# Nine raw slots and three split pairs in the space of seven and four

**Profiler page.** How to read it: one execution, slowest core, us unless ns; L and a number is a source line. 1 busy time by engine, 2 the same in 40 slices (tenths; PEclk the granted TensorE clock), 3 DMA queues, 4 the chain that set the end, 5 groups by cost and what they waited for, 6 DMA issues and landing times.

```text
span 305.2 us, 2923 instructions; the slowest of 8 cores (299.9 to 305.2 us)
## 1 busy us (share of the span) xinstructions
PE 246.2 (81%) x1070; PEld 172.0 (56%) x1070; DVE 220.3 (72%) x200; ACT 203.8 (67%) x207; POOL 16.6 (5%) x32
## 2 busy tenths in 40 slices
PE   0008996739989997789997899988999998777974
PEld 0004442228758886558874688866866554435763
DVE  3242643586978973888779897887988788779981
ACT  2456832254698884676979769678787676759741
POOL 8300000030000000000000000000000000000320
PEclk9999999966999999999999999999999999999979
DMA  7999999999999999999999999998999999999901
GB/s 223 294 341 332 349 328 332 331 326 338 336 347 334 338 340 336 351 335 337 299 345 343 348 347 340 339 348 282 289 319 344 336 335 341 307 329 345 286 7 34
DMA packets 14213, 95.44 MB, mean 313 GB/s; under 512 B 1768, under 2 KB 1784, under 8 KB 3320
## 3 DMA queue, kind: packets, MB, share of 16 engines
q1 hardware_dynamic: 13984, 95.23, 93.8%
q10 hardware_dynamic: 152, 0.02, 0.1%
q0 software_dynamic: 64, 0.01, 0.0%
HBM read 95.00 MB, written 0.26 MB: 312 GB/s over the span
## 4 chain that ended last, share of the span: by engine, by line
DMA 57%; DVE 17%; PE 12%; ACT 8%; issue 3%; POOLq 1%; SPq 1%; ACTq 0%
DMA raw<-qkv_pieces 24%; DMA raw<-ctx_pieces 18%; DMA raw<-ow_pieces 15%; DVE w L645 12%; ACT w L368 7%; PE ps L932 6%; PE ps L899 2%; PE ps L906 2%; POOLq L96 1%; PE ps L863 1%; DVE aw L652 1%; ACT ctx_space L349 1%; DVE xT L629 0%; PE ps L880 0%; PE ps L961 0%
## 5 line engine op out<-in xcount | busy, mean ns | idle before, releaser
L645 DVE TENSOR_TENSOR w<-raw,w 128x2048 fp32r<-128x2048 f32 (+1 forms) x72 | 160.8, 2244 | 35.4 <-ACT w L368 35.2
L368 ACT ACTIVATE w<-raw 128x2048 fp32r<-128x2048 f32 (+1 forms) x72 | 134.1, 1877 | 37.1 <-DMA raw<-qkv_pieces 23.0
L899 PE MATMUL ps<-w,xT 128*128 128x512 f32 x256 | 68.0, 408 | 1.1 <-issue 0.6
L932 PE MATMUL ps<-w,xT 128*128 128x512 f32 x192 | 53.0, 416 | 12.1 <-DVE w L645 10.6
L899 PEld LDWEIGHTS ps<-w,xT 128*128 128x128 f32 x256 | 49.6, 199 | 11.4 <-issue 1.6
L932 PEld LDWEIGHTS ps<-w,xT 128*128 128x128 f32 x192 | 35.0, 194 | 26.3 <-DVE w L645 16.6
L906 PE MATMUL ps<-w,xT 128*128 128x512 f32 x128 | 36.4, 406 | 0.4 <-DVE w L645 0.2
L349 ACT ACTIVATE ctx_space<-raw,quant,inv_s 128x2048 uint8<-128x2048 f32 x8 | 16.8, 2094 | 25.1 <-DMA raw<-ctx_pieces 22.5
L906 PEld LDWEIGHTS ps<-w,xT 128*128 128x128 f32 x128 | 25.0, 199 | 7.0 <-DVE w L645 2.1
L932 PE MATMUL ps<-w,att 128*128 128x512 f32 x96 | 25.4, 404 | 3.4 <-DVE w L645 3.1
L932 PEld LDWEIGHTS ps<-w,att 128*128 128x128 f32 x96 | 17.2, 188 | 12.8 <-DVE w L645 5.7
(11 more groups left out here) (134 smaller groups left out, 191.5 us busy)
## 6 DMA issues: line engine op xcount, KB each, us to landing
raw<-qkv_pieces SPq DMA_DIRECT2D x48, 1024.0 KB, 17.3
raw<-ctx_pieces SPq DMA_DIRECT2D x15, 1024.0 KB, 17.6
raw<-ow_pieces SPq DMA_DIRECT2D x15, 1024.0 KB, 9.5
raw<-base_pieces SPq DMA_DIRECT2D x6, 1024.0 KB, 9.5
raw<-base_pieces SPq DMA_DIRECT2D x4, 512.0 KB, 8.9
ctx_space<-aw_pieces SPq DMA_DIRECT2D x2, 544.0 KB, 14.8
x<-x_in SPq DMA_DIRECT2D x1, 1024.0 KB, 5.3
raw<-ctx_pieces SPq DMA_DIRECT2D x2, 512.0 KB, 9.4
```

The lines of the kernel that those rows point to most:

```text
L368: act.activation(w[:, i % SLOTS, 0, part], raw[:, slot, part], ACT.Copy).then_inc(w_hi_ready, 1)
L645: dve.tensor_tensor(w[:, i % SLOTS, 1, part], raw[:, slot, part], w[:, i % SLOTS, 0, part].bitcast(fp32), ALU.subtract).then_inc(w_ready, 1)
L899: pe.matmul(rows, lhs(j * KP + k, part), w[:, slot, 0, columns(k)], start=opens and j == 0 and k == 0 and part == 0, stop=False)
L932: ins = pe.matmul(ps[:, BANK[s, c], :], lhs(j * KP + k), w[:, i % SLOTS, part, columns(k)], start=opens and k == 0, stop=closes and k == K ...
```

**Timings so far.**

| what | value |
|---|---|
| median of 3 runs (lowest, highest) | 304.68 us (304.3, 306.52) |
| profiled execution: its own time, its span | 306.98 us, 305.2 us |
| busy: PE, VectorE, ScalarE, GpSimd | 246.2, 220.3, 203.8, 16.6 us |
| moved by DMA | 95.44 MB, mean 313 GB/s |
| DMA queue of the weights | 93.8% of 16 engines' span |
| split, ScalarE (line 368) x72, mean | 1877 ns |
| split, VectorE (line 645) x72, mean | 2244 ns |
| chain that ended last | DMA 57%, VectorE 17%, PE 12%, ScalarE 8% |
| issue to landing of a 1 MB piece, median: qkv, o, b | 17.3, 9.5, 9.5 us |

**Reference program.**

```python
x = x + fake_quant(layernorm(x)) @ fake_quant(ctx_4096)          # [2,128,2048] @ [2,2048,2048]
qkv = layernorm(x) @ qkvw + qkvb                                  # 2048 x 6144, 32 heads of 64
x = x + softmax(q @ k.T / 8) @ v @ ow + ob                        # ow 2048 x 2048
n = layernorm(x)
h = n @ A.T                                                       # 8 experts of rank 16
combine = top-2 of softmax(n @ W_router.T), normalised
x = x + n @ W_base.T + b_base + ((h * combine) @ B.T) * 2
```

**Patch.** The raw ring grows from 7 to 9 slots and the pairs of split halves shrink from 4 to 3, in the same space. The copy of h's parts on ScalarE (`store_h_parts`) moves from behind the split of base piece 3 to behind that of base piece 2. Where `w` is indexed or `w_used` awaited, SLOTS becomes W_SLOTS; SLOTS stays 4 for the quantised context.

```diff
-RING = 7
+RING = 9
 SLOTS = 4
+W_SLOTS = 3
 FLIGHT = 3
...
-        w = sb("w", [P, SLOTS, 2, PIECE], f32r)
+        w = sb("w", [P, W_SLOTS, 2, PIECE], f32r)
...
             def split(i):
 
                 slot, count = weight_ring(i)
                 part = HALVES[1] if i in HURRY else slice(0, PIECE)
-                if i >= SLOTS:
-
-                    act.wait_ge(w_used, i - SLOTS + 1)
+                if i >= W_SLOTS:
+
+                    act.wait_ge(w_used, i - W_SLOTS + 1)
                 act.wait_ge(raw_in[slot], count)
-                act.activation(w[:, i % SLOTS, 0, part], raw[:, slot, part], ACT.Copy).then_inc(w_hi_ready, 1)
+                act.activation(w[:, i % W_SLOTS, 0, part], raw[:, slot, part], ACT.Copy).then_inc(w_hi_ready, 1)
...
+                if i == first_b + 2:
+                    store_h_parts()
                 if i == first_b + 3:
-                    store_h_parts()
                     load_table(ACT.Exp)
 
                     act.wait_ge(route_arg, 1)
...
             def three_products(i, lhs, rows, opens=True, before_low=None):
 
                 s, c, j = ORDER[i]
-                slot = i % SLOTS
+                slot = i % W_SLOTS
```

More of the change, by code:

```diff
@@ L354, in split_first_half @@
                 slot, _ = weight_ring(i)
-                act.wait_ge(w_used, i - SLOTS + 1)
+                act.wait_ge(w_used, i - W_SLOTS + 1)
                 act.wait_ge(half_in[HURRY[i]], 16)
-                act.activation(w[:, i % SLOTS, 0, HALVES[0]], raw[:, slot, HALVES[0]], ACT.Copy).then_inc(half_hi_ready, 1)
+                act.activation(w[:, i % W_SLOTS, 0, HALVES[0]], raw[:, slot, HALVES[0]], ACT.Copy).then_inc(half_hi_ready, 1)
             def split(i):
@@ L636, in split_first_half @@
                 dve.wait_ge(half_hi_ready, HURRY[i] + 1)
-                dve.tensor_tensor(w[:, i % SLOTS, 1, HALVES[0]], raw[:, slot, HALVES[0]],
-                                  w[:, i % SLOTS, 0, HALVES[0]].bitcast(fp32), ALU.subtract).then_inc(half_ready, 1)
+                dve.tensor_tensor(w[:, i % W_SLOTS, 1, HALVES[0]], raw[:, slot, HALVES[0]],
+                                  w[:, i % W_SLOTS, 0, HALVES[0]].bitcast(fp32), ALU.subtract).then_inc(half_ready, 1)
             def split(i):
@@ L644, in split @@
                 dve.wait_ge(w_hi_ready, i + 1)
-                dve.tensor_tensor(w[:, i % SLOTS, 1, part], raw[:, slot, part], w[:, i % SLOTS, 0, part].bitcast(fp32),
+                dve.tensor_tensor(w[:, i % W_SLOTS, 1, part], raw[:, slot, part], w[:, i % W_SLOTS, 0, part].bitcast(fp32),
                                   ALU.subtract).then_inc(w_ready, 1)
@@ L931, in own_pass @@
                     for k in steps:
-                        ins = pe.matmul(ps[:, BANK[s, c], :], lhs(j * KP + k), w[:, i % SLOTS, part, columns(k)],
+                        ins = pe.matmul(ps[:, BANK[s, c], :], lhs(j * KP + k), w[:, i % W_SLOTS, part, columns(k)],
                                         start=opens and k == 0, stop=closes and k == KP - 1)
```

**Estimate beforehand.** It took the kernel as bound by its weight stream where the ring acts, with the last stage on the path to the end: 304.7 + 2.8 = 307.5 us, less 0.3 for the deeper ring, 307.2 us, range 304.8 to 309.0.

**After the run.** The edit cost 2.3% of the run time.

The changed kernel takes 311.89 us (median of 4 runs, 311.16 to 312.3) against 304.49 us before (the median of four runs by now): the ratio is 1.0226, with a 95% interval of 1.0188 to 1.0264. The prediction was 307.2 us and a range up to 309.0: the direction holds, the size is under half, and a time over 1% slower had a chance of 0.37 where within 1% had 0.55.

The account below looks back on a forecast made before the run.

Parts of the forecast that it names:

- the way of the delay: Base stage: ScalarE's split of base piece 3 waits for PE, delaying VectorE, routing, GpSimd and the end by 2.8 us.
- The ring wins nothing: Weight stream, 200 to 220 us: two more raw slots could win at most the 1.8 us gap, and weren't expected to.
- credited 0.3 us: Whole kernel: 0.3 us taken off the forecast for small gains of the deeper ring, 307.5 to 307.2 us.
- The split of base piece 3 waits for PE's second low pass, and GpSimd starts 2.8 us later: Base stage: split starts at 284.1 us, not near 279.7; GpSimd starts at 290.0 us, not 287.21.
- The 0.3 us that the prediction hoped for from the earlier copy: Fold of h on PE: storing h's parts earlier lets it start perhaps 0.3 us sooner, 284.1 us for 284.4.
- GpSimd's 4.51 us stays what it was: Behind the routing: GpSimd's operation keeps its 4.51 us, starting at 290.0 us in place of 287.21.
- Behind GpSimd PE's passes keep their price: End of kernel: PE has only the remaining base passes behind GpSimd, so just the 2.8 us delay reaches the end.

**Why the prediction got the direction and missed the size.**

The cause of the loss is three pairs of halves together with the order of ScalarE's and VectorE's work: the split of base piece 3 waits for PE to give a pair back, and the routing of the experts, which PE's last passes need, stands behind that split. Three pairs with the ring left at seven slots took 311.96 us, as slow as the whole change (311.89); nine slots and three pairs with the routing ahead of the split took 305.89 us, ratio 1.0038. The copy of h's parts, which three pairs force ahead of the split, has a smaller share: moved by itself, with four pairs and seven slots, it cost 0.78% (0.39 to 1.17%).

The prediction had the way of the delay right. The steps that failed are two prices behind it, both read on one core that wasn't like the others: that GpSimd's weighting of h lasts 4.51 us before and after, and that PE's passes behind it keep their price.

- **The ring wins nothing.** Held in the main. The prediction took a DMA stream that is busy nearly throughout (shares of 1.00 and 0.91 before) for one that two more slots can't speed up, and credited 0.3 us. The median landing of a qkv piece grew from 17.3 to 23.2 us with two more pieces asked for and no higher rate (338 GB/s against 343 from 180 to 200 us): the pieces wait in the queue. The last whole o piece was there 1.2 us earlier on the slowest core, but with three pairs and seven slots the last layer norm came 0.7 us earlier still than with nine (271.9 against 272.6 us, median of the cores), so not even the 0.3 is shown.
- **The split of base piece 3 waits for PE's second low pass, and GpSimd starts 2.8 us later.** The mechanism held: ScalarE was idle 3.20 us ahead of that split until PE's passes ended. On the core that was read the size held too: counted from the end of PE's low-rank products, from which h comes, GpSimd's weighting started 6.6 us behind before, and after the change 9.6 us behind on every core, 3.0 us later. The 0.3 us that the prediction hoped for from the earlier copy is in this: the fold of h (PE adds up the copied parts of h) came 0.86 us behind those products in place of 1.30. On six other cores the fold hadn't waited for the copy (0.84 to 0.87 us before and after), GpSimd had started 5.6 us behind, and the delay is 3.9 us.
- **GpSimd's 4.51 us stays what it was.** This step failed. It is true of the one core that was read, and false of the other seven, which took 2.46 us before and 4.51 after. The operation itself needs 0.40 us when VectorE is idle; the rest is waiting for VectorE's splits, one in the first case and two in the second. The prediction took a wait for a duration. On those seven cores VectorE's next split had still to wait for ScalarE's high half when the routing was done, and GpSimd got in behind that split; once the routing is later, the high half is there first, VectorE goes straight on to its splits, and GpSimd waits for two. So on six cores GpSimd starts 3.9 us later and takes 2.05 us longer; 0.8 us of that PE had had to spare, so it turns h (transposes it for its last products) 5.2 us later (13.3 us behind the fold in place of 8.1) where the prediction had 2.8.
- **Behind GpSimd PE's passes keep their price.** This step failed on three cores of eight, the slowest among them: after waiting 1.52 and then 2.80 us, PE ran the next 20 products of the base stage in 7.51 us on the slowest, at a granted clock of 0.50 to 0.82 (295 to 305 us), and in 6.46 us on the two others. With the weighting done by VectorE, and so without the wait of 2.80 us, the kernel took 307.82 us and ran them in 4.94 us at 1.00. On the core that was read they had taken 6.42 us, at a clock of 0.57 from 292 to 296 us, and on the other seven 4.83. Cores of the changed kernel with the same waits and the clock at 1.00 ended 2.7 us sooner, counted from the fold. That term was missing, and the time is that of the slowest core.

The sum on the slowest core of each profiled run: the last whole o piece is there 1.23 us earlier; from there to the fold of h is 1.85 us longer, where PE's low-rank products took 4.46 us (at a clock of 0.50 from 275 to 279 us) against 2.24 (at 1.00), a stretch that varies from 2.24 to 4.58 us over the cores of the kernel before; GpSimd starts 3.44 us later, counted from the fold; and from PE's turning of h to the last addition it is 1.16 us longer. Together 5.22 us, the difference of the two spans. The medians lie 7.4 us apart: the execution that was read before had taken 306.98 us, 2.5 above the median. Its slowest core had GpSimd's 4.51 us and PE's low clock already, reached the last addition 19.9 us behind the fold where the others needed 16.6, and had a span of 305.2 us where the next had 303.4. The prediction added a delay read there to the median, 304.7 us. The median of the cores tells it without that scatter: 16.6 us from the fold to the last addition before, 21.9 after.

What the runs leave open: why only some cores fall to the low clock after the same wait, why GpSimd, begun 0.23 us into a split in place of 0.06 to 0.10, waits for the next split too, and how the 0.78% of the moved copy splits between GpSimd's wait and the clock.

**What to carry to other kernels.**

Where engines work in program order, a buffer taken from one pool can delay everything that stands behind the first instruction that waits for it: before shrinking a pool, look for a latency chain behind that instruction (here the routing, behind a split), and put the chain ahead of it. The DMA stream with a share of 1.00 gained nothing from two more slots. And read a row on every core before pricing with it, and hold the execution that was read against the median: an operation that needs 0.40 us alone and lasts 2.46 us on some cores and 4.51 on others is a wait, and changes with what it waits for.

**What the runs showed of the hardware.**

A GpSimd multiplication of 64 x 128 elements in SBUF took 0.40 us with VectorE idle. Begun 0.06 to 0.10 us into the first of two VectorE splits (subtractions of two SBUF operands, 2.28 us each), on seven cores of the kernel before, it took 2.45 to 2.49 us: it ended 0.26 us after the first split, and the second took 2.49 us. Begun 0.23 us into the first, on all cores of the changed kernel, it took 4.51 us and ended 0.26 us after the second. The Trainium skill, SBUF — State Buffer, "Who interferes with whom" and "Summary: rules for kernel authors", says that a VectorE instruction with two SBUF inputs contends with a GpSimd instruction that reads SBUF, and that the later one is blocked fully until the first has finished. The 0.40 and 2.46 us agree with that. The 4.51 us don't, and here the measurement decides: GpSimd waited not only for the split that had begun ahead of it but for the next one too.

PE's granted clock fell to 0.50, the level of 1.2 GHz, in 295 to 300 us of the changed kernel's slowest core, where PE had been busy for 2.12 us between waits of 1.52 and 2.80 us. Its core 0 had the same waits and stayed at 1.00.
